# The product with the values as two pieces of 256 queries among the score tiles of an attention kernel

### What does this kernel compute?

```python
q = x @ q_w.T + q_b                      # 4096 tokens
k = xd @ k_w.T + k_b                     # xd: 2048 tokens, after the convolution
v = xd @ v_w.T + v_b
att = jnp.einsum('bhnd,bhmd->bhnm', q, k) * scale
att = jax.nn.softmax(att, axis=-1)
out = jnp.einsum('bhnm,bhmd->bhnd', att, v)
...
return out @ out_w.T + out_b
```

### What does the change do?

The product with the values of a step is made in two pieces of 256 queries. The first stands after the second score tile and the second maximum matmul of the next step; the other stays at the step's end, behind the other two of each and behind a segment where there is one. For the first and the last step of a block (kt 0 and 15) the product stays in one piece of 512 queries at the step's end. The two pieces write different columns of the same bank, and the semaphore that tells of the product is raised by the last.

```diff
--- before.py
+++ after.py
@@ -87,6 +87,8 @@
     HT = QT // 2
     HN = HT * P
     AHEAD = 3
+    PIECES = 2
+    PIECE = CH // PIECES
     SCALE = float(D) ** -0.5
     LAST = NCH - 1
 
@@ -437,18 +439,26 @@
                 e.matmul(bank, keys[rows, b % NG * GP + g // 2, kt * P:(kt + 1) * P],
                          queries[rows, b % SLOTS, g // 2, :]).then_inc(s_score, 1)
 
-            def times_v(step):
+            def times_v(step, piece):
+
+
                 b, kt = divmod(step, KT)
-                e.wait_ge(s_exp, G * (step + 1))
-                if step == 0:
-                    e.wait_ge(s_values, KT // 2)
-                    e.wait_ge(s_pv_zero, 1)
-                elif kt == 0:
-                    e.wait_ge(s_sums, b)
+                whole = kt in (0, KT - 1)
+                if whole and piece < PIECES - 1:
+                    return
+                if whole or piece == 0:
+                    e.wait_ge(s_exp, G * (step + 1))
+                    if step == 0:
+                        e.wait_ge(s_values, KT // 2)
+                        e.wait_ge(s_pv_zero, 1)
+                    elif kt == 0:
+                        e.wait_ge(s_sums, b)
+                cols = slice(piece * PIECE, (piece + 1) * PIECE) if not whole else slice(0, CH)
                 for g in range(G):
-                    ins = e.matmul(pv_bank[32 * g:32 * g + VW, :], values[:, kt, b % NG * G + g, :],
-                                   probs[(G * step + g) % RING], start=(kt == 0), stop=(kt == KT - 1))
-                ins.then_inc(s_pv, 1)
+                    ins = e.matmul(pv_bank[32 * g:32 * g + VW, cols], values[:, kt, b % NG * G + g, :],
+                                   probs[(G * step + g) % RING][:, cols], start=(kt == 0), stop=(kt == KT - 1))
+                if piece == PIECES - 1:
+                    ins.then_inc(s_pv, 1)
 
             def divide_sums(b):
                 i, bank = lend(("div", b))
@@ -594,6 +604,8 @@
                 for g in range(G):
                     score_tile(b, kt, g)
                     at = max_scores(at, min(at + 1, end) if g < G - 1 else end)
+                    if step > 0 and g < G - 1 and (g + 1) * PIECES % G == 0:
+                        times_v(step - 1, (g + 1) * PIECES // G - 1)
                 if kt == KT - LEAD + 1 and b + 1 < NB:
                     place_max(b + 1)
                 if kt == 1 and b % 2 == 0 and b + 2 < NB:
@@ -603,8 +615,9 @@
                 for c, i in segments.get((b, kt), ()):
                     segment(c, i)
                 if step > 0:
-                    times_v(step - 1)
-            times_v(STEPS - 1)
+                    times_v(step - 1, PIECES - 1)
+            for piece in range(PIECES):
+                times_v(STEPS - 1, piece)
             divide_sums(NB - 1)
             for h in range(2):
                 turn_attn(LAST, h, lend(("ta", LAST, h)))
```

### What did one profiled run look like?

The page is one execution under the profiler, slowest core; times in us unless marked ns, Lnnn a source line. Parts: engine busy times, 40 slices in busy tenths (PEclk is TensorE's granted clock), DMA queues, the critical chain, the costliest instruction groups (busy, mean ns, idle before and its releaser), DMA issues. The chain is left out here.

```text
span 1866.1 us, 30053 instructions
## 1 busy us (share of the span) xinstructions
PE 1718.6 (92%) x10294; PEld 756.7 (41%) x10294; DVE 1344.8 (72%) x1390; ACT 1203.4 (64%) x2306; POOL 480.8 (26%) x608
## 2 busy tenths in 40 slices
PE   5669999999999999999999999999999999999986
PEld 3333333344433444344433444334433444334435
DVE  5677888876688667876688767886688767886505
ACT  4216777776677666776677756776677766776672
POOL 6225321222301430122402421113402322014403
PEclk8859999999999999999999999999999999999998
DMA  6831010201011010101002010100102010100000
GB/s 173 148 69 43 12 41 1 41 2 35 1 28 21 1 35 7 41 1 35 2 7 41 2 35 7 41 2 12 24 7 40 1 35 7 33 9 1 7 18 12
DMA packets 35652, 50.28 MB, mean 27 GB/s; under 512 B 4852, under 2 KB 19588, under 8 KB 35476
## 3 DMA queue, kind: packets, MB, share of 16 engines
q1 hardware_dynamic: 35504, 48.37, 11.8%
HBM read 30.83 MB, written 16.78 MB: 26 GB/s over the span
## 5 line engine op out<-in xcount | busy, mean ns | idle before, releaser
L699 DVE TENSOR_REDUCE maxes<-wide 128x2 f32<-128x1024 f32 x1024 | 1210.5, 1222 | 379.7 <-PE wide L416 379.4
L929 ACT ACTIVATE ring<-bank 128x512 f32<-128x512 f32 x2009 | 1046.9, 604 | 427.6 <-PE bank L437 422.4
L416 PE MATMUL wide<-keys,queries 48*128 48x512 f32 x2048 | 807.8, 467 | 29.3 <-DVE maxes L699 12.7
L437 PE MATMUL bank<-queries,keys 50*128 50x512 f32 x2009 | 749.6, 450 | 63.8 <-ACT ring L929 58.6
L437 PEld LDWEIGHTS bank<-queries,keys 50*128 50x128 f32 x2009 | 334.7, 185 | 705.2 <-ACT ring L929 548.3
L449 PE MATMUL bank<-ring,values 128*17 128x512 f32 x4096 | 539.7, 599 | 4.5 <-ACT ring L929 3.6
L416 PEld LDWEIGHTS wide<-keys,queries 48*128 48x128 f32 x2048 | 334.5, 187 | 87.8 <-issue 73.0
L1183 POOL TENSOR_TENSOR relu<-relu 128x512 f32<-128x512 f32 x56 | 58.3, 1042 | 390.1 <-ACT relu L980 390.1
L449 PEld LDWEIGHTS bank<-ring,values 128*17 128x17 f32 x4096 | 67.9, 95 | 138.4 <-ACT ring L929 87.3
L527 PE MATMUL bank<-attn_all,w 128*128 128x256 f32 x480 | 120.9, 396 | 0.0
L527 PEld LDWEIGHTS bank<-attn_all,w 128*128 128x128 f32 x480 | 88.0, 193 | 27.2 <-ACT ring L929 17.1
(11 more groups left out here) (148 smaller groups left out, 819.0 us busy)
## 6 DMA issues: line engine op xcount, KB each, us to landing
queries<-q_parts SPq DMA_DIRECT2D x96, 128.0 KB, 4.1
q_parts<-part SPq DMA_DIRECT2D x32, 256.0 KB, 2.0
keys<-k_parts SPq DMA_DIRECT2D x48, 128.0 KB, 4.6
x<-x SPq DMA_DIRECT2D x8, 512.0 KB, 6.1
out<-x SPq DMA_DIRECT2D x16, 256.0 KB, 2.2
ring<-x SPq DMA_DIRECT2D x2, 1024.0 KB, 6.8
k_parts<-part SPq DMA_DIRECT2D x8, 256.0 KB, 5.2
queries<-mrows SPq DMA_DIRECT2D x128, 4.0 KB
```

Of the source, the lines that this page charges most:

```text
L416: ins = e.matmul(bank[:, half * BANK:(half + 1) * BANK], queries[rows, b % SLOTS, gp, q * P:(q + 1) * P], keys[rows, b % NG * GP + gp, at ...
L437: e.matmul(bank, keys[rows, b % NG * GP + g // 2, kt * P:(kt + 1) * P], queries[rows, b % SLOTS, g // 2, :]).then_inc(s_score, 1)
L699: e.tensor_reduce(maxes[:, b % 2, q, 2 * gp:2 * gp + 2, at], wide[n % 2][:, :].rearrange("p (j n) -> p j n", j=2), AX_X, ALU.max) \
L929: e.activation(probs[n % RING], banks[USE["s", n][0]], ACT.Exp).then_inc(s_exp, 1)
```

### How fast was the old version?

| | before |
|---|---|
| time, median of 3 runs | 1868.07 us (1867.56 to 1870.21) |
| time of the profiled execution | 1867.89 us |
| its span | 1866.1 us |
| TensorE busy (matmul) | 1718.6 us, 92% |
| VectorE busy | 1344.8 us, 72% |
| ScalarE busy | 1203.4 us, 64% |
| GpSimd busy | 480.8 us, 26% |
| granted TensorE clock, 400 to 1800 us | 1.00 |

### Did it help?

The edit saved 3.8% of the run time.

The kernel with the change takes 1797.8 us (median of 4 runs, 1794.46 to 1800.28) against 1867.82 us before (1867.33 to 1870.21): the ratio is 0.9622, with a 95% interval from 0.9604 to 0.9639. That is 70 us less, or 3.8%. The forecast was 1821 us.

A forecast was written before the change was run, and what follows sets the result against it. TensorE's order, with a 0.46 us stall per step, was taken to bound the kernel. A step falling from 2.60 to about 2.50 us gains about 0.10 us in 448 steps: 47 us, about 1821 us, range 1775 to 1888 us.

The forecast's parts named there:

- this filled wait: TensorE's steady loop: the fourth score tile waits for the first exponential's bank, a 0.46 us stall per step, filled by half the product.
- the second hand-over from tiles to product: Split step on TensorE: the change adds one more passage from score tiles to product, costing 0.43 - 0.24 = 0.19 us.
- a piece at 0.56 us: Half product on TensorE: 0.13 us fixed part plus 0.85 / 2 takes 0.56 us.
- The fixed 0.13 us in a piece's price: Product on TensorE: its fixed part, paid by each piece, was taken to be the 0.13 us of its weight loads.
- The sum: New split step on TensorE: 2 x (0.24 + 0.43 + 0.56) = 2.46 us, with the banks free in time.
- That correction: Second tile after a product starts 0.34 us behind the first, not 0.24; counted in part, the step is about 2.50 us.
- The way to a slower kernel: Hand-overs count in full: step 2.66 us, 0.06 longer, time about 1895 us; slower by over 0.2% had chance 0.26.
- Its floor: VectorE's 2.36 us busy per step as lower limit; reaching it would give 107 us less, 1761 us, held for unlikely.

### Why was the prediction right, and its gain too small?

**What bounded the kernel before: right, and the main cause.** The prediction said that neither ScalarE nor VectorE filled the 2.60 us step, but that TensorE stood still while the fourth score tile waited for ScalarE to free one of three banks, and that the half product would fill that time. The measured outcome, 70 us or 3.8% less, comes from this filled wait. Three things show it. With the exponentials cut to half their queries, the old order fell from 1868.4 to 1775.6 us, and there the change gave almost nothing: the new order took 1771.4 us, 4 us less in place of 70. With the shorter wait, what the split saved on the tiles (60 us in the timelines) was about what it cost on the product (57 us). With the product split but left at the step's end the time did not move (1869.5 us, ratio 1.0005). And over the whole trace the stretches of score tiles fell by 127.6 us while all other work beside the product stayed at 310.7 us.

**Why both the split and the place are needed.** With the whole product moved behind the second tile the time did not fall (1873.6 us, ratio 1.001, 0.9994 to 1.0026; the fastest of its ten runs, at the highest granted clock of the ten, 0.972, took 1861.9 us, still 64 us more than with the change). Between two products there were still four tiles in a row, and four took 1.67 us where two took 0.67. Not the place in the step counts, but how many tiles follow each other before other work comes: with three banks the fourth waits.

**The price: right in size, one reason for it not borne out.** The prediction priced the second hand-over from tiles to product at 0.19 us and a piece at 0.56 us. The trace has 0.33 us from the second tile to the piece and 0.56 from the piece to the next tile, and two tiles with their hand-over take 0.67 us, as summed (0.24 + 0.43). By those terms the tiles should gain (0.46 - 0.19) x 448 = 121 us and the product cost (2 x 0.56 - 0.98) x 448 = 63 us; the trace has 127.6 and 57.9. The fixed 0.13 us in a piece's price was taken, with an "if", from the weight loads of a product, which take 0.13 us. That reason is not borne out: with both pieces side by side there were two sets of weight loads, and the two took 0.99 us against 0.98 for the whole product. The fixed part is paid once for each change from tiles to the product and back; that it equals the time of the weight loads may be chance.

**The step that was off.** The sum gave a step of 2.46 us (by which the time would have been about 1805 us), and I raised it to 2.50, because the second tile after a product starts 0.34 us behind the first and not 0.24. That correction was wrong. The 0.34 us are there after the change too, but the product then follows 0.33 us behind the second tile, and not 0.43 as behind a tile that has waited: the tenth of a microsecond is counted once, in the one interval or in the other. Measured, the split step is 2.45 us; 0.15 x 448 is 67 us of the 70 measured, and the forecast had 47. The way to a slower kernel, with 0.34 + 0.43 + 0.56 us for each half, counted it twice for the same reason.

**What holds now.** With half the exponential the split step stayed at 2.45 us, so ScalarE does not set it. It is TensorE's own sequence: twice 0.34 us from a tile to the second, 0.33 to the piece and 0.56 to the next tile. VectorE does not set it either, as far as the trace tells; no run changed VectorE's work. In the changed kernel 879 of its 1024 reductions start within 0.13 us of the end of the matmuls that they read, so it follows TensorE. Its floor was also lower than the 2.36 us that the prediction took: those run from the start of one reduction to the end of the next, and a lone one takes 1.22, so two in direct succession start 1.14 us apart, which gives 2.28 us a step. The 64 products that stay whole keep their wait: at a block's boundary the trace after still has steps of 2.69 us. With half the exponential the new kernel fell by another 26 us, most of it there.

**The second piece costs 0.13 us only where it stands apart.** Two pieces side by side took 0.99 us against 0.98 for the whole, but 0.56 each with tiles between, which in 448 steps came to 57.9 us. The Trainium skill, in "TensorE: Matmul & The Clock Gate", section "Step-by-step: what each phase is for", says that the drain of one matmul is hidden under the fill of the next. The run with the pieces side by side agrees: 16 matmul records of half the columns took 0.01 us more than 8 of all columns. Of the other case "TensorEngine Tiling (Array Packing)" in the Trainium skill says, under "Key Properties", that changing the tiling mode drains the engine; the trace agrees in that a tile is followed by a tile after 0.24 us and by the product after 0.33 to 0.43, but no run here separates that drain from the change of operands.

### What carries over to other kernels?

Where an engine with few buffers fills them faster than its reader empties them, count how many fills stand in a row before other work comes: put independent work behind every run that the buffers can hold, in pieces if need be, and price each piece from the gap between the starts of its neighbours. Read the wait from the starts of instructions, not from the idle column. The page before gave the score tiles only 58.6 us of waiting for ScalarE, but the 432 plain runs of four (1.5 to 1.75 us each) took 709 us where 432 x 1.15 = 497 would do, 1.15 us being a run without a wait, up to the product: most of the 212 us was hidden under the modelled ends of matmuls. And do not count a gap twice by adding intervals of which one belongs to a waiting instruction.

### What did the runs show that was not expected?

Splitting every matmul of a product into two of half the columns cost nothing measurable where the halves stood together (1.0005, 0.9995 to 1.0014), though the product's weight loads rose from 4096 to 7680 (busy time of all weight loading 860.5 us against 756.7). A short insertion shields less than a long one: behind 0.58 us of transposes a pair of tiles took 0.84 us, behind 1.92 us of matmuls 0.67. The kernel with the whole product moved spread from 1861.9 to 1874.8 us over ten runs, mostly near 1874, where each of the other kernels kept within 6 us. The spread goes with the granted clock, 0.971 to 0.972 in the three fastest runs and 0.963 to 0.964 in the six slowest; its only trace is of the fastest execution, and why this kernel was granted less stays open.
